# Attention with experts: five pairs of key steps added by DMA, three closing products, a later division

**Profile.** How to read it: one execution, slowest core, us unless ns; L and a number is a source line. 1 busy time by engine, 2 the same in 40 slices (tenths; PEclk the granted TensorE clock), 3 DMA queues, 4 the chain that set the end, 5 groups by cost and what they waited for, 6 DMA issues and landing times. The chain is left out here.

```text
span 4248.0 us, 76758 instructions
## 1 busy us (share of the span) xinstructions
PE 4011.3 (94%) x22852; PEld 1333.7 (31%) x22852; DVE 2829.5 (67%) x2936; ACT 2461.4 (58%) x4558; POOL 2910.1 (69%) x825
## 2 busy tenths in 40 slices
PE   5999995899999999999999999999999999999969
PEld 3444442222222222222222222222222222222224
DVE  4333336877777777777777777777777777777334
ACT  2222221466666666666666666666666666666711
POOL 0000001588888888888888888888888888888843
PEclk9999997899999999999999999999999999999989
DMA  3444433333343343434343434343333333333257
GB/s 115 143 135 134 141 124 97 77 81 90 84 96 82 92 97 82 98 81 98 75 101 69 109 70 103 82 97 79 97 84 90 80 90 88 92 86 91 60 206 276
DMA packets 289342, 432.26 MB, mean 102 GB/s; under 512 B 52320, under 2 KB 216672, under 8 KB 272512
## 3 DMA queue, kind: packets, MB, share of 16 engines
q1 hardware_dynamic: 256192, 259.45, 20.3%
q0 software_dynamic: 24320, 154.29, 17.1%
q10 hardware_dynamic: 8640, 16.78, 1.0%
HBM read 209.07 MB, written 102.83 MB: 73 GB/s over the span
## 5 line engine op out<-in xcount | busy, mean ns | idle before, releaser
L1083 DVE TENSOR_REDUCE part<-mx 128x1 f32<-128x1024 f32 x2016 | 2367.7, 1219 | 780.5 <-PE mx L846 777.4
L1201 ACT ACTIVATE probs<-ex 128x512 f32<-128x512 f32 x4096 | 2169.6, 607 | 767.3 <-PE ex L1248 745.9
L1136 POOL TENSOR_TENSOR acc<-acc,probs 128x2048 f32<-128x2048 f32 x512 | 2360.1, 4610 | 47.9 <-POOL acc L1136 32.9
L1248 PE MATMUL ex<-q_exp,k_exp 98*128 98x512 f16 x4096 | 1322.9, 382 | 44.0 <-ACT probs L1201 36.6
L846 PE MATMUL mx<-k_max,q_max 96*128 96x512 f16 x4096 | 1209.4, 381 | 19.9 <-DMA q_max<-qk_scratch 13.1
L1256 PE MATMUL o_ps<-probs,v_sb 128*32 128x512 f32 x8192 | 1077.1, 603 | 0.3 <-ACT o_sb L1172 0.2
L1248 PEld LDWEIGHTS ex<-q_exp,k_exp 98*128 98x128 f16 x4096 | 368.7, 96 | 1189.9 <-ACT probs L1201 839.4
L846 PEld LDWEIGHTS mx<-k_max,q_max 96*128 96x128 f16 x4096 | 369.0, 98 | 574.4 <-DVE part L1083 182.9
L1118 POOL DMA_DIRECT2D probs<-probs x128 | 111.4, 870 | 403.5 <-PE o_ps L1256 395.7
L202 POOL DMA_DIRECT2D xs<-in_L_attn_x x14 | 10.5, 750 | 480.6 <-PEq L457 480.2
L467 PE MATMUL mm<-xt,qk_w 128*128 128x512 f16 x1536 | 335.7, 380 | 0.0
(11 more groups left out here) (151 smaller groups left out, 1172.4 us busy)
## 6 DMA issues: line engine op xcount, KB each, us to landing
probs<-probs POOLq DMA_DIRECT2D x128, 1024.0 KB, 7.0
qk_scratch<-qk_out SPq DMA_DIRECT2D x128, 256.0 KB, 2.1
q_max<-qk_scratch SPq DMA_DIRECT2D x192, 128.0 KB, 2.5
k_max<-qk_scratch SPq DMA_DIRECT2D x192, 128.0 KB, 2.5
k_exp<-qk_scratch SPq DMA_DIRECT2D x192, 128.0 KB, 2.9
q_exp<-qk_scratch SPq DMA_DIRECT2D x192, 128.0 KB, 2.5
xs<-in_L_attn_x POOLq DMA_DIRECT2D x16, 1024.0 KB, 6.5
v_scratch<-v_out SPq DMA_DIRECT2D x64, 256.0 KB, 2.4
```

The costliest lines, as they stand in the source:

```text
L1083: nc.vector.reduce_max(part[:, u, n:n + 1], mx[(u * (GR + 1) + n) % 2][:, :], AX.X).then_inc(mx_read, 1)
L1136: nc.gpsimd.tensor_tensor(acc[:, u, :, :], a, term(v, ADDED[n][0]), ALU.add).then_inc(on_pool, 1)
L1201: nc.scalar.activation(probs[:, SLOT[s], h, :], ex[position(n) % EXB][:, :], ACT.Exp, scale=SCALE).then_inc(p_ready, 1)
L1248: nc.tensor.matmul(ex[position(n) % EXB][:, :], k_exp[:, s // TT, h, s % TT * P:(s % TT + 1) * P], q_exp[:, u, h, :], start=True, stop=Tru ...
```

**Timings so far.**

| what | value |
|---|---|
| time, median of 3 | 4254.26 us (4249.69 to 4255.31) |
| the profiled execution, its time | 4249.69 us |
| its span in the trace | 4248.0 us |
| TensorE busy | 4011.3 us (94%) |
| GpSimd busy | 2910.1 us (69%) |
| VectorE busy | 2829.5 us (67%) |
| ScalarE busy | 2461.4 us (58%) |
| additions by GpSimd, 576 of them | 2360.1 + 289.6 us |
| pairs added by DMA, 128 of them | 7.0 us each from issue to landing |
| closing products | 2048 with probabilities, 231.9 us busy |

**Task.**

```python
xn = _layernorm(x)                                  # x: 4 x 2048 x 512, f32
q, k, v = heads(xn @ w_qkv)                         # 16 heads of 32
q, k = _spectral_filter(q, mask), _spectral_filter(k, mask)
attn = softmax(einsum('bhqd,bhkd->bhqk', q, k) / sqrt(32))
attention = einsum('bhqk,bhkd->bhqd', attn, v).reshape(B, S, D) @ w_out + b_out
x = x + attention + experts(xn)                     # top-1 routing, capacity 100
```

**Change tried.** Two pairs of steps added by DMA become five, and four steps that go to the closing by themselves become two, so that the closing has three terms where it had five. GpSimd makes 8 additions a unit for 9. The last two additions of a unit and its division move to later places: the division of unit v stands in unit v + 2. SyncE sends the rows of maxima between the denominators and the inverses, where they stood behind both. The order of TensorE's work is another one, with the same counts.

```diff
-    CLOSED = [12, 13, 14, 15]
-    MERGED = [3, 8]
-    ADDED = [(1, 0), (2,), (5,), (6,), (7,), (3,), (10,), (11,), (8,)]
+    CLOSED = [14, 15]
+    MERGED = [1, 3, 6, 8, 11]
+    ADDED = [(5, 0), (1,), (3,), (10,), (6,), (13,), (8,), (11,)]
     ADDS = len(ADDED)
     SHARED = 4
-    ALONE = MERGED + [12, 13, 14, 15, 0, 7]
+    ALONE = MERGED + [14, 15, 0]
...
-    INVERT_AT = 26
-    READ_SUMS_AT = 5
-    CLOSE_AT = 22
+    INVERT_AT = 30
+    READ_SUMS_AT = 7
+    CLOSE_AT = 20
...
-    ORDER = ("SSGSSVSGSSGSVSGSSSGSSGSSGSSGVSSSGGSCVSSGSGSSVGSSGSVGSGSSVSGSGVGSGSSGSSVGSGVGSGSSSGSVSS"
-             "GTSVVSGSSSGSGSSVSSGGSSVSSGSSVG")
+    ORDER = ("SSSGSGSSVSGSSGSVSSGSGVSSSGSSGSGSCVSSGGSSVGSSGSVGSGSSSGVSGSSSGSVSSSGSGVGSSSGSVGSGSSVV"
+             "SSGSTSVSSGGSSSVGSGSVSSGGSSSVSG")
...
# SyncE, in unit():
                     if before:
-                        denominators(v - 1, (c + 1) % 2)
+                        dense(v - 1, (c + 1) % 2)
...
+                    if settled:
+                        store(v - 2, c % 2)
                     if not in_quad and more:
                         sp.wait_ge(pv_done, v * STEPS + (FREE_PV + STEPS // 2))
                         load_kv(qb + 1, 0)
                     if in_quad or more:
                         rows(v + 1, (c + 1) % 2)
                     if before:
-                        store(v - 1, (c + 1) % 2)
+                        inverses(v - 1, (c + 1) % 2)
...
# GpSimd, in unit():
                     if before:
-                        add(v - 1, 1 - u, 8)
+                        add(v - 1, 1 - u, 6)
+                        add(v - 1, 1 - u, 7)
+                    merge(v, 0)
+                    if settled:
+                        divide(v - 2, v2 - 1, u)
+                    merge(v, 1)
                     add(v, u, 0)
                     add(v, u, 1)
-                    merge(v, 0)
+                    merge(v, 2)
                     add(v, u, 2)
+                    merge(v, 3)
                     add(v, u, 3)
                     add(v, u, 4)
-                    merge(v, 1)
+                    merge(v, 4)
                     add(v, u, 5)
-                    add(v, u, 6)
-                    if before:
-                        divide(v - 1, v2 - (1 - u), 1 - u)
-                    add(v, u, 7)
```

More of the change, by code:

```diff
@@ L887, in attend @@
     LATE = 1
-    ORDER = ("SSGSSVSGSSGSVSGSSSGSSGSSGSSGVSSSGGSCVSSGSGSSVGSSGSVGSGSSVSGSGVSGSSGSSVGSGVSGSSSGSVSS"
-             "GTSVVSGSSSGSGSSVSSGGSSVSSGSSVG")
+    ORDER = ("SSSGSGSSVSGSSGSVSSGSGVSSSGSSGSGSCVSSGGSSVGSSGSVGSGSSSGVSGSSSGSVSSSGSGVGSSSGSVGSGSSVV"
+             "SSGSTSVSSGGSSSVGSGSVSSGGSSSVSG")
     assert [ORDER.count(k) for k in "SGVCT"] == [EXPS, GR, STEPS, 1, 1]
@@ L983, in store, with dense @@
                     sp.dma_start(a_dram[v], a_sb[:, u, :]).then_inc(stored[u], 16)
-                def denominators(v, u):
+                def dense(v, u):
                     sp.wait_ge(d_read, v + 2)
@@ L989, in denominators, with inverses @@
                         sp.dma_start(d_dense[h * DH:(h + 1) * DH, :], d_sb[h * DH:h * DH + 1, u, :].rearrange("o (r n) -> o r n", r=DH)).then_inc(dense_in, 16)
+                def inverses(v, u):
                     sp.wait_ge(inverted, v + 3)
@@ L995, in denominators, with unit @@
                         sp.dma_start(inv_sb[h * DH:(h + 1) * DH, u, :], inv_dram[v, h].partition_broadcast(DH)).then_inc(inv_in, 16)
-                def unit(qb, c, before, more):
+                def unit(qb, c, before, settled, more):
                     v = qb * CPB + c
@@ L1040, in _ @@
                 for c in range(CPB):
-                    unit(0, c, c > 0, True)
+                    unit(0, c, c > 0, c > 1, True)
                 with sp.Fori(1, QB - 1) as qb:
                     for c in range(CPB):
-                        unit(qb, c, True, True)
+                        unit(qb, c, True, True, True)
                 for c in range(CPB):
-                    unit(QB - 1, c, True, False)
-                denominators(UNITS - 1, 1)
+                    unit(QB - 1, c, True, True, False)
+                dense(UNITS - 1, 1)
+                inverses(UNITS - 1, 1)
+                store(UNITS - 2, 0)
                 store(UNITS - 1, 1)
@@ L1136, in add, with unit @@
                     nc.gpsimd.tensor_tensor(acc[:, u, :, :], a, term(v, ADDED[n][0]), ALU.add).then_inc(on_pool, 1)
-                def unit(v, v2, u, before):
+                def unit(v, v2, u, before, settled):
                     if before:
-                        add(v - 1, 1 - u, 8)
+                        add(v - 1, 1 - u, 6)
[4 more added lines that the diff above has]
+                    merge(v, 1)
                     add(v, u, 0)
                     add(v, u, 1)
-                    merge(v, 0)
+                    merge(v, 2)
                     add(v, u, 2)
+                    merge(v, 3)
                     add(v, u, 3)
                     add(v, u, 4)
-                    merge(v, 1)
+                    merge(v, 4)
                     add(v, u, 5)
-                    add(v, u, 6)
-                    if before:
-                        divide(v - 1, v2 - (1 - u), 1 - u)
-                    add(v, u, 7)
-                unit(0, 0, 0, False)
-                unit(1, 0, 1, True)
-                with pool.Fori(1, UNITS // 2) as i:
-                    unit(i * 2, i, 0, True)
-                    unit(i * 2 + 1, i, 1, True)
-                add(UNITS - 1, 1, 8)
+                unit(0, 0, 0, False, False)
+                unit(1, 0, 1, True, False)
+                with pool.Fori(1, UNITS // 2) as i:
+                    unit(i * 2, i, 0, True, True)
+                    unit(i * 2 + 1, i, 1, True, True)
+                add(UNITS - 1, 1, 6)
+                add(UNITS - 1, 1, 7)
+                divide(UNITS - 2, UNITS // 2 - 1, 0)
                 divide(UNITS - 1, UNITS // 2 - 1, 1)
```

**Estimate beforehand.** TensorE was taken to set the pace, busy 3260 of attention's 3370 us. Removing 1.72 us from each of 64 units saves 110 us, less a few us once, giving 4146 us, 8 times in 10 between 4127 and 4196.

**Outcome.** New time over old: 1.0251, so slower.

The changed kernel takes 4359.5 us (median) against 4254.26 us: a ratio of 1.0251, 95% interval 1.0238 to 1.0264. It is slower, by 105 us, where 4146 us was forecast. The first profiled execution of the changed kernel was disturbed (4766.89 us at a mean granted clock of 0.827), so all rows of it here are of another execution, of 4361.97 us (span 4360.3 us), profiled in the first experiment.

A forecast was written before the change was run, and what follows sets the result against it.

The forecast's parts named there:

- The removed work: TensorE's closing: two of five terms go, 2 x 0.86 = 1.72 us a unit, 110 us over 64 units.
- a few us once: Ends of attention: the division two units on and one more pair of additions at the end cost this, once.
- The forecasts for the other engines: GpSimd 42.5 us busy in a unit of some 48.9; pairs about 53% of DMA time beside 12.6% loads; ScalarE has room.
- everything of it lies on the path, as TensorE does all else as before: TensorE in attention: the whole 110 us taken from the closings comes off the kernel's time.
- the slots and the closing: Slots freed 4 to 10 us before their exponential; GpSimd's last additions end some 9 us in, closing asks at about 16.
- The rival that I named: Late pairs hold an exponential or the closing 3 us every unit: 192 us against 110, about 4335 us; slower: 0.08.

The follow-up runs named there:

- the first experiment: The changed kernel run again with no edit, to get a trace at full clock: 4361.63 us, ratio 1.0256 to the kernel before.
- loads moved: Changed kernel with SyncE's loads of q_max and the first k_max sent behind q_exp's, some 10 us after ScalarE's jump: 4332.77 us, ratio 1.0186 to the kernel before.

**Why the prediction was wrong.**

The changed kernel was forecast to take 4146 us and took 4359.5. The removed work was sized nearly right. Two closing terms at 0.86 us were to go from each of 64 units, 110 us in all: two terms of the closing measure 1.90 us where four measured 3.62, and an undisturbed unit takes 48.6 us where one took 50.2 before (and 50.5 against 48.85 us with ScalarE's loop written out in both). With the loops written out the change is worth 89 us and not 110: a unit gains 1.6 us and not 1.72, the first two units take 3.6 us longer, and the stretch behind the last exponential takes 5 us longer, where "a few us once" was allowed for both ends.

The forecasts for the other engines held too, or nearly. GpSimd was to be busy 42.5 us in a unit, and is 41.8; the DMA engines were to be busy about 66% of the time in units of 48.9 us, and are 70% in those of 48.85 us with the loop written out (65% in the changed kernel). The pairs' landing stays at 7.1 us in the median.

The step that failed is "everything of it lies on the path, as TensorE does all else as before". It took what stands between the units, where an engine's loop jumps back, for free, and the added DMAs for harmful only through the slots and the closing. The main cause of the measured slowdown is that ScalarE's instruction fetch, each time its loop jumps back, now starts only when the megabyte of the unit's fifth pair, the last that GpSimd has a DMA add, has about landed: 2.5 to 4.3 us after ScalarE's last exponential, where it was 0.0 to 0.3 us. ScalarE's gap at the jump grew from about 2.0 us to between 4.3 and 6.3 us, TensorE's from about 1.1 us to between 3.8 and 5.9 us, and at each of the 30 jumps TensorE's clock falls to 1.2 GHz for 3.4 to 10.2 us, 208 us in all, where before it fell at none. The proof is two-sided. With ScalarE's 64 units written out, so that it never jumps in attention, the changed kernel took 4141.3 us instead of 4361.6, and the kernel before 4230.2 instead of 4251.5. So the jumps cost 220 us in the changed kernel and 21 us in the one before: 199 us lost, against 89 us won, makes the 110 us by which it is slower in these runs (105 us in the first comparison). With the loop's body four units long, 14 jumps in place of 30, it took 4225.5 us. With the pair at the jump cut from 128 to 8 partitions, which leaves its sums incomplete, and the loop as it was, it took 4252.0 us (4218.6 to 4268.1).

Of the 220 us, TensorE's standstills are 163.3 - 7.2 = 156 us by the waits of the two traces. An undisturbed unit written out is about 0.24 us slower, 15 us over 62 units, so 220 + 15 - 156 = 79 us are left for the clock. That is a remainder and not a measurement, 2.6 us a jump. It fits 49.9 to 51.6 us in the unit behind a jump against 48.6, and, with the pair cut, two units behind jumps that took 48.5 us at full clock and 51.5 us with a fall.

The rival that I named, pairs that land late and hold an exponential for 3 us in every unit, had the right victim and the wrong way. The exponential is held by its own instructions and not by its slot, and at every second unit only, but for twice as long and with the clock behind it. It gave 4335 us, and all outcomes slower had a chance of 0.08. A standstill of 2.0 us at every second unit could be read in the trace of before, in ScalarE's 2 us gaps and in units of 50.2 and 51.5 us in turn, and I had looked at three units without asking why one of them was longer.

The Trainium skill, TensorE: Matmul & The Clock Gate, section HAM oscillation — how this bites in real kernels, tells of a kernel whose every turn of the loop waits for data and starts again at the low clock. The changed kernel's trace agrees, with one fall at each of its 30 jumps. With the pair at the jump cut to 8 partitions, standstills of 1.7 to 2.9 us were still followed by a fall at 26 of 30 jumps; in the kernel before, those of 0.8 to 1.5 us, in another order of TensorE's work, were followed by one at none.

Left open: by what the fetch is held until the pair's packets are done (the runs show that it is, and not the mechanism), and why the clock held at four of the jumps with the pair cut, where the gaps were like those of the others. A later place for the fifth pair, or another pair of steps, was not tried.

**What to carry to other kernels.**

A loop's jump back can be a wait of its own: on ScalarE it was one of about 2 us here even with no pair in flight, and the whole cost was 21 us for 30 jumps; the loops of the other engines were not tried. Look for it where units alternate in length, and where a gap has "issue", or a releaser that the code doesn't wait for, as its cause. When DMAs are added, ask what is in flight at each jump of the engine that holds up the pacing one; a large one there can cost more than the work it saves (199 us against 89 here). A longer loop body on that one engine takes the cost away roughly in proportion, here 136 us for 16 jumps.

**What the runs showed of the hardware.**

- With a 1 MB accumulating DMA in flight, ScalarE's fetch at a jump started 2.5 to 4.3 us after its last instruction. At all 74 jumps of three kernels (changed, loads moved, body of four) it started between 0.6 us before and 0.5 us after the end of that DMA's last packet; with none in flight it started within 0.3 us of the last instruction.
- A standstill of TensorE of about 2 us, at an otherwise dense stretch, was followed by 1.2 GHz in 26 of 30 cases, one of about 1.1 us, in the kernel before, in none of 30.
- Written out, ScalarE's code made 113 fewer instruction packets (55 against 168), not more, and each unit 0.24 us longer.
- Raising the DMA engines' busy share in attention from 37% to 70% left undisturbed units with a gain of 1.6 us of the 1.72 taken out, and ScalarE's exponentials at 602 ns (607 before).
